# Gate and up products of a feed-forward block in Strassen's seven-product form

## The diff under test

The 24 chunks of hidden channels are paired into 12 quads for each half of the tokens. A quad takes two chunks by two groups of 512 tokens and splits the contraction into two halves of 512, which makes a 2x2 by 2x2 block product, for gate and for up. It is computed with seven block products of four matmuls instead of eight (Winograd's variant). The corners A, B, C, D of gate and of up lie in all eight banks.

VectorE makes the sums of weight blocks for the next quad (`w_sum`), subtracts between banks and copies (`w_pre`, `final`) and multiplies (`h_mult`). ScalarE copies banks aside (`m5_copy`, `corner_copy`), puts a negated bank into another bank (`z_copy`), onto which TensorE accumulates, and takes SiLU. The sums of token blocks are made once for each half, two by VectorE and three by GpSimd. Weights have two slots; the load of a quad is in two pieces, each waiting for products of the quad two before it. Eight of the sixteen tiles of `x1T` are transposed between the tiles of the first down stage, and down uses three pairs of banks in turn in place of four.

```diff
 def _down_bank(t, n):
-    return 2 * ((t + 2) % 4) + n
+    return (4, 2, 0)[(t % 8) % 3] + n
+
+
+GU_ORDER = ("M5g", "N2g", "M5u", "N2u", "M1g", "M3g", "Q4g", "M1u", "M7g", "N6g", "M3u", "Q4u", "M7u", "N6u")
+GU_A = {"g": 6, "u": 2}
+GU_B = {"g": 7, "u": 3}
+GU_C = {"g": 4, "u": 0}
+GU_D = {"g": 5, "u": 1}
+HO = tuple(range(0, 11)) + tuple(range(12, 23)) + (11, 23)
+
+
+def _gu_done(j, name):
+    return 14 * j + GU_ORDER.index(name) + 1
...
+    wslot = [at16("t_w0", o_X + 49152, 7168), at16("t_w1", o_xb + 16384, 7168)]
...
+    def xblk(kb, gi):
+        return x1T[:, 4 * kb:4 * kb + 4, TG * gi:TG * (gi + 1)]
+
+    x_form = {"M5": xblk(1, 1), "N2": xblk(0, 0), "M1": tx[0], "M3": tx[1], "Q4": tx[2],
+              "M7": xblk(1, 0), "N6": xblk(0, 1)}
+    w_at = {"M5": 0, "M3": 1, "Q4": 2, "N6": 3, "M7": 4, "N2": 5, "M1": 6}
+
+    def part(j, i):
+        o = D * ((1, 2, 0), (0, 1, 2))[j // NQ][i // 2] + TG * (i % 2)
+        return yb[:, o:o + TG]
+
+    def w_form(j, m, u):
+        o = 1024 * w_at[m] + 512 * u
+        return wslot[j % 2][:, o:o + 512]
...
         def wgu_load(j):
-            if j >= 4:
-                e.wait_ge(s_gu, 4 * (j - 4) + 4)
-            e.dma_start(
-                out=wgu[:, 2048 * (j % 4):2048 * (j % 4 + 1)].rearrange("p (w f) -> p w f", f=1024),
-                in_=wgu_d[j % HCN].rearrange("w p f -> p w f")).then_inc(s_wgu[j % 4], 16)
+            w = wslot[j % 2]
+            if j >= 2:
+                e.wait_ge(s_gu, _gu_done(j - 2, "Q4u"))
+            e.dma_start(out=w[:, 0:3072], in_=wgu_d[j % NQ][:, 0:3072]).then_inc(s_wgu[j % 2], 16)
+            if j >= 2:
+                e.wait_ge(s_gu, _gu_done(j - 2, "N6u"))
+            e.dma_start(out=w[:, 3072:4096], in_=wgu_d[j % NQ][:, 3072:4096]).then_inc(s_wgu[j % 2], 16)
+
+        def x_sums(hh):
+            e.wait_ge(s_x1T, 8 * (hh + 1))
+            if hh == 1:
+                e.wait_ge(s_gu, _gu_done(NQ - 1, "N6u"))
+            e.tensor_tensor(out=tx[2], in0=xblk(1, 0), in1=xblk(0, 0), op=ALU.subtract).then_inc(s_xp, 1)
+            e.wait_ge(s_xp, 3 * hh + 1)
+            e.tensor_tensor(out=xblk(1, 0), in0=xblk(1, 0), in1=xblk(1, 1), op=ALU.add).then_inc(s_xp, 1)
+            e.wait_ge(s_xt, 2 * hh + 2)
+            e.tensor_tensor(out=xblk(0, 1), in0=xblk(0, 0), in1=xblk(0, 1), op=ALU.add).then_inc(s_xp, 1)
 
         slab_load(0)
...
-            transposes(t - LAG)
+            if t < 8 + LAG:
+                transposes(t - LAG)
+
+        def product(j, name):
+            m, u = name[0:2], name[2]
+            if m == "M5":
+                bank, opens = GU_A[u], True
+            elif m == "N2":
+                bank, opens = GU_B[u], True
+            elif m == "M3":
+                bank, opens = GU_A[u], False
+            elif m == "Q4":
+                bank, opens = GU_B[u], False
+            elif m == "N6":
+                bank, opens = GU_D[u], False
+            else:
+                bank, opens = GU_C[u], False
+            w = w_form(j, m, 0 if u == "g" else 1)
+            x = x_form[m]
+            for kk in range(4):
+                mm = e.matmul(pb[bank], w[:, 128 * kk:128 * (kk + 1)], x[:, kk, :],
+                              start=(opens and kk == 0), stop=(kk == 3), skip_group_check=True)
+            mm.then_inc(s_gu, 1)
+
+        def quad(j):
+            hh, q = j // NQ, j % NQ
+            if q == 0:
+                e.wait_ge(s_x1T, 8 * (hh + 1))
+                if hh == 0:
+                    e.wait_ge(s_y1, 28)
+                else:
+                    e.wait_ge(s_y2, 15)
+            else:
+                e.wait_ge(s_silu, 4 * j)
+            e.wait_ge(s_wf, 3 * j + 2)
+            product(j, "M5g")
+            product(j, "N2g")
+            if q == 0:
+                if hh == 1:
+                    e.wait_ge(s_y2, 15)
+            else:
+                e.wait_ge(s_cp, 4 * j)
+            product(j, "M5u")
+            if q == 0 and hh == 1:
+                e.wait_ge(s_y2, 16)
+            product(j, "N2u")
+            e.wait_ge(s_w, 2 * j + 1)
+            e.wait_ge(s_wf, 3 * j + 3)
+            if q == 0:
+                e.wait_ge(s_xt, 2 * hh + 2)
+            product(j, "M1g")
+            product(j, "M3g")
+            if q == 0:
+                e.wait_ge(s_xp, 3 * hh + 1)
+            product(j, "Q4g")
+            e.wait_ge(s_w, 2 * j + 2)
+            product(j, "M1u")
+            if q == 0:
+                e.wait_ge(s_xp, 3 * hh + 2)
+            e.wait_ge(s_z, 2 * j + 1)
+            product(j, "M7g")
+            if q == 0:
+                e.wait_ge(s_xp, 3 * hh + 3)
+            product(j, "N6g")
+            product(j, "M3u")
+            product(j, "Q4u")
+            e.wait_ge(s_z, 2 * j + 2)
+            product(j, "M7u")
+            product(j, "N6u")
 
         for hh in range(2):
...
+            for q in range(NQ):
+                quad(NQ * hh + q)
             if hh == 0:
                 e.wait_ge(s_wd, 64)
-                e.wait_ge(s_x1T, NT)
             for tt in range(8):
                 t = 8 * hh + tt
                 for n in range(2):
-                    if tt >= 4:
-                        e.wait_ge(s_y2, 2 * (t - 4) + n + 1)
-                    for hc in range(HCN):
+                    if tt >= 3:
+                        e.wait_ge(s_y2, 2 * (t - 3) + n + 1)
+                    elif tt == 0 and n == 0:
+                        e.wait_ge(s_silu, 4 * NQ * (hh + 1))
+                    for i, hc in enumerate(HO):
                         if tt == 0 and n == 0:
-                            if hc == 0:
-                                e.wait_ge(s_h, 2 * HCN * (hh + 1) - 2)
-                            if hc == HCN - 1:
-                                e.wait_ge(s_h, 2 * HCN * (hh + 1))
+                            if i == 0:
+                                e.wait_ge(s_h, 4 * NQ * (hh + 1) - 4)
+                            if i == HCN - 2:
+                                e.wait_ge(s_h, 4 * NQ * (hh + 1))
                         mm = e.matmul(pb[_down_bank(t, n)],
                                       h[:, hc * 1024 + 128 * tt:hc * 1024 + 128 * (tt + 1)],
                                       wd[:, D * hc + TG * n:D * hc + TG * (n + 1)],
-                                      start=(hc == 0), stop=(hc == HCN - 1))
+                                      start=(i == 0), stop=(i == HCN - 1))
                     mm.then_inc(s_dn, 1)
+                if hh == 0 and tt < 4:
+                    transposes(8 + 2 * tt)
+                    transposes(9 + 2 * tt)
...
+        def m5_copy(j, i):
+            e.wait_ge(s_gu, _gu_done(j, "M5" + "gu"[i]))
+            if j == 0:
+                e.wait_ge(s_x1, 14)
+            elif j == NQ:
+                e.wait_ge(s_yst[0], 32)
+            else:
+                e.wait_ge(s_w, 2 * j - 1 + i)
+            e.activation(out=part(j, i), in_=pb[GU_A["gu"[i]]], func=AF.Copy, bias=0.0, scale=1.0).then_inc(s_p5, 1)
+
+        def corner_copy(j, i):
+            u = "gu"[i // 2]
+            e.wait_ge(s_gu, _gu_done(j, ("M3", "Q4")[i % 2] + u))
+            if j == 0:
+                e.wait_ge(s_x1, 15 + i // 2)
+            elif j == NQ:
+                e.wait_ge(s_yst[1 + i // 2], 48)
+            else:
+                e.wait_ge(s_fin, 4 * j - 3 + (1, 0, 3, 2)[i])
+                if i >= 2:
+                    e.wait_ge(s_h, 4 * j - 5 + i)
+            e.activation(out=part(j, 2 + i), in_=pb[(GU_A, GU_B)[i % 2][u]], func=AF.Copy,
+                         bias=0.0, scale=1.0).then_inc(s_cp, 1)
+
+        def z_copy(j, i):
+            u = "gu"[i]
+            e.wait_ge(s_gu, _gu_done(j, "M1" + u))
+            if i == 1 and j > 0:
+                e.wait_ge(s_h, 4 * j)
+            if j == 0:
+                e.wait_ge(s_y1, 30 + 2 * i)
+            elif j == NQ:
+                e.wait_ge(s_y2, 16)
+            e.activation(out=pb[GU_D[u]], in_=pb[GU_C[u]], func=AF.Copy, bias=0.0, scale=-1.0).then_inc(s_z, 1)
+
+        def silu(j, i, bank):
+            if j > 0:
+                e.wait_ge(s_h, 4 * (j - 1) + i + 1)
+            e.activation(out=sg[i], in_=pb[bank], func=AF.Silu, bias=0.0, scale=S_DEQ).then_inc(s_silu, 1)
...
+            for q in range(NQ):
+                j = NQ * hh + q
+                m5_copy(j, 0)
+                m5_copy(j, 1)
+                z_copy(j, 0)
+                corner_copy(j, 0)
+                silu(j, 0, GU_A["g"])
+                corner_copy(j, 1)
+                z_copy(j, 1)
+                silu(j, 1, GU_B["g"])
+                e.wait_ge(s_fin, 4 * j + 1)
+                silu(j, 2, GU_C["g"])
+                corner_copy(j, 2)
+                e.wait_ge(s_fin, 4 * j + 2)
+                silu(j, 3, GU_D["g"])
+                corner_copy(j, 3)
             for tt in range(8):
+                if hh == 0 and tt < 4:
+                    x1T_evict(8 + 2 * tt)
+                    x1T_evict(9 + 2 * tt)
                 rstd(NT + 8 * hh + tt)
...
```

(188 more changed lines are left out.)

## What the kernel has to compute

```python
qkv = query @ W_qkv.T + b_qkv               # q and v used, 16 heads
# Haar wavelet mix of q and v along the sequence, product, inverse
x  = layernorm(x + mix(q, v) @ W_out.T + b_out)
gate = x @ (w_gate / 127).T                 # w_gate, w_up: int8 range, 3072 x 1024
up   = x @ (w_up / 127).T
h    = silu(gate) * up                      # 3072 hidden channels
x  = layernorm(x + h @ (w_down / 127).T)    # w_down: 1024 x 3072
```

## Where the time went without the edit

| | |
|---|---|
| median of 3 executions | 723.48 us (721.86 to 828.07) |
| profiled execution | 719.16 us, slowest core's span 717.6 us |
| TensorE matmul busy | 680.7 us, 95% of the span, 3,200 matmuls |
| VectorE busy | 268.9 us, 37% |
| ScalarE busy | 146.7 us, 20% |
| chain that ended last | TensorE 93%, DMA 4% |
| of it gate and up (L329) / down (L347) | 46% / 23% |
| granted TensorE clock, 190 to 700 us | 1.00 |

### One profiled run, no edit

How to read it: one execution, slowest core, us unless ns; L and a number is a source line. 1 busy time by engine, 2 the same in 40 slices (tenths; PEclk the granted TensorE clock), 3 DMA queues, 4 the chain that set the end, 5 groups by cost and what they waited for, 6 DMA issues and landing times.

```text
span 717.6 us, 8656 instructions; the slowest of 8 cores (712.5 to 717.6 us)
## 1 busy us (share of the span) xinstructions
PE 680.7 (95%) x3200; PEld 309.7 (43%) x3200; DVE 268.9 (37%) x428; ACT 146.7 (20%) x251; POOL 66.1 (9%) x104
## 2 busy tenths in 40 slices
PE   0599999988999999999999999999999999999996
PEld 0144444434554444444444444444444444444442
DVE  0229687689982122111222324321122111123323
ACT  1333343402433211111111000111111111100000
POOL 3012211201001101101010000010101100000000
PEclk9789999998999999999999999999999999999999
DMA  8949999919106722122220111023222131000111
GB/s 218 310 110 194 178 206 210 218 34 183 20 1 235 258 66 88 60 89 84 63 89 30 58 59 58 31 90 88 80 68 89 58 89 60 2 29 35 55 58 59
DMA packets 27417, 71.89 MB, mean 100 GB/s; under 512 B 4208, under 2 KB 4208, under 8 KB 25840
## 3 DMA queue, kind: packets, MB, share of 16 engines
q0 software_dynamic: 19968, 50.34, 28.3%
q1 hardware_dynamic: 7408, 21.01, 8.7%
HBM read 53.51 MB, written 8.39 MB: 86 GB/s over the span
## 4 chain that ended last, share of the span: by engine, by line
PE 93%; DMA 4%; DVE 1%; issue 1%; SPq 0%; ACT 0%; DVEq 0%; ACTq 0%
PE pb L329 46%; PE pb L347 23%; PE pb L261 13%; PE pb L268 7%; DMA t_X<-x 4%; PE pb L247 2%; PE pb L281 1%; DVE t_bst L472 1%; SPq L156 0%; ACT L373 0%; DVE t_xbf L420 0%; DVE t_yb L491 0%; ACT t_rs L373 0%; SPq L154 0%; DVE t_mv L474 0%
## 5 line engine op out<-in xcount | busy, mean ns | idle before, releaser
L329 PE MATMUL pb<-t_x1T,t_wgu 128*128 128x512 bf16 x1536 | 332.5, 379 | 0.0
L329 PEld LDWEIGHTS pb<-t_x1T,t_wgu 128*128 128x128 bf16 x1536 | 150.1, 98 | 180.0
L347 PE MATMUL pb<-t_wd,t_h 128*128 128x512 bf16 x768 | 166.1, 379 | 0.0
L508 DVE TENSOR_TENSOR t_h<-pb,t_sg 128x512 bf16<-128x512 f32 x96 | 66.4, 692 | 260.4 <-PE pb L329 260.4
L347 PEld LDWEIGHTS pb<-t_wd,t_h 128*128 128x128 bf16 x768 | 75.1, 98 | 90.6
L399 ACT ACTIVATE t_sg<-pb 128x512 f32<-128x512 f32 x96 | 57.3, 597 | 255.2 <-PE pb L329 255.1
L261 PE MATMUL pb<-t_xbf,t_slab 128*128 128x512 bf16 x448 | 96.9, 379 | 0.0
L203 POOL DMA_DIRECT2D t_wgu<-wgu x48 | 34.1, 732 | 391.5 <-PE pb L329 391.5
L261 PEld LDWEIGHTS pb<-t_xbf,t_slab 128*128 128x128 bf16 x448 | 43.8, 98 | 52.9 <-issue 0.3
L268 PE MATMUL pb<-t_wo,t_mix 128*128 128x512 bf16 x256 | 60.2, 391 | 2.3 <-DVE t_yb L491 2.2
L519 DVE SCALAR_TENSOR_TENSOR t_yb<-pb,t_x1n 128x512 f32<-128x512 f32 x32 | 22.1, 692 | 97.6 <-PE pb L347 97.3
(11 more groups left out here) (44 smaller groups left out, 168.3 us busy)
## 6 DMA issues: line engine op xcount, KB each, us to landing
t_wgu<-wgu POOLq DMA_DIRECT2D x48, 512.0 KB, 3.7
t_xr<-xn SPq DMA_DIRECT2D x16, 512.0 KB, 9.3
t_xr<-bout POOLq DMA_DIRECT2D x16, 512.0 KB, 8.3
y<-t_yb SPq DMA_DIRECT2D x15, 512.0 KB, 2.6
t_wd<-wd POOLq DMA_DIRECT2D x4, 1536.0 KB, 6.8
t_X<-x SPq DMA_DIRECT2D x4, 1024.0 KB, 20.4
t_X<-x POOLq DMA_DIRECT2D x4, 1024.0 KB, 22.1
t_slab<-wq POOLq DMA_DIRECT2D x8, 256.0 KB, 11.6
```

Source lines behind the costliest of these rows:

```text
L329: mm = e.matmul(pb[bank], w[:, ws * 1024 + 128 * kk:ws * 1024 + 128 * (kk + 1)], x1T[:, kk * TOK + g * TG:kk * TOK + (g + 1) * TG], start= ...
L347: mm = e.matmul(pb[_down_bank(t, n)], h[:, hc * 1024 + 128 * tt:hc * 1024 + 128 * (tt + 1)], wd[:, D * hc + TG * n:D * hc + TG * (n + 1)], ...
L508: e.tensor_tensor(out=h[:, hc * 1024 + gi * TG:hc * 1024 + (gi + 1) * TG], in0=pb[2 * p + 1], in1=sg[:, TG * p:TG * (p + 1)], op=ALU.mult) ...
```

## A guess before measuring

The prediction took TensorE to bound the changed stretch: 723.5 us, less 41.6 for matmuls, plus 4 for quads, 5 for the two starts and 2.5 for sums in the projection's tail, gave 693 us, range 683 to 711.

## On the chip

The changed kernel took 694.23 us (median of 4 executions, 693.38 to 696.73) against 722.67 us. In the profiled executions the slowest core's span went from 717.6 to 695.2 us, and it is core 1 in both. These took 719.16 and 696.73 us, the second being the slowest of its four.

What follows compares the result with a forecast made beforehand.

Steps and rivals of the forecast that it cites:

- The forecast saving of 41.6 us on the matmuls: Gate and up stretch: 1,344 matmuls instead of 1,536, 192 fewer at 216 ns, saving 41.6 us on the path.
- The other engines' work: Each quad of 12.1 us: VectorE's estimated 10.0 us and ScalarE's 7.2 us both fit beside the matmuls.
- the first correction: Next quad's C bank: its first correction is done about 0.5 us before TensorE needs it, the others earlier.
- The allowance of 0.1 to 0.3 us for each quad: Quads' chains through all eight banks and tight weight loads: 0.1 to 0.3 us a quad, 4 us in all.
- The late weights: Weights' last piece landing after 7.4 us instead of 3.7: some 3 us in each of 24 quads, 72 us, 761 us total.
- The cost of starting the first half: First quad needs corrections from VectorE and ScalarE after statistics and a table load of 1.28 us: 3 us allowed.
- the sums in the tail of the output projection: Sums of token blocks and first weights cost VectorE about 5 us, of which 2 to 3 reach the path.
- The second half's start: Start of the second half of gate and up: 2 us allowed.

## Looking back

### Why the prediction was right, and which of its terms were not

**The cause.** The kernel is faster because TensorE does 192 matmuls fewer (56 instead of 64 in each of 24 quads, a quad being two chunks of hidden channels by two groups of 512 tokens) in a stretch that TensorE bounds. Before, 1,536 gate and up matmuls took 332.5 us, 216 ns each, with no idle time ahead of them. With seven products a quad takes 12.08 us, 56 times 216 ns, in the steady part of both halves. With one product of each seven computed twice, and all else as in the changed kernel, a quad took 13.82 us (64 times 216 ns) and the kernel 734.2 us instead of 694.2. The forecast saving of 41.6 us on the matmuls was right. About a third of it went back into the starts: the kernel with the doubled products does as many matmuls as the kernel before, which took 721.3 us beside it, and is 12.9 us slower.

**The other engines' work fits, as said.** The prediction put 10.0 us of VectorE and 7.2 us of ScalarE into a quad of 12.1 us from the durations of similar passes. The new passes between banks took 695 ns and 584 to 601 ns, as the old ones did. The prediction also followed the order of the instructions through a quad and found the first correction (the difference of two products that VectorE writes into the bank onto which TensorE then accumulates) ready 0.5 us before TensorE needs it; the trace has 0.53 us (ready at 301.96, needed at 302.49).

**The allowance of 0.1 to 0.3 us for each quad, 4 us in all, was too much.** On the slowest core TensorE's list of waits has nothing in a quad behind the first of each half. The late weights that the prediction named as the way to a slower kernel did not come: their last piece landed 3.0 us after its issue in the median, and VectorE never waited for it. The margin came from the shorter landing. VectorE began the sum 3.8 us after the issue and not the 4.3 us that the prediction had worked out, so the 3.7 us of the larger loads before, on which it relied, would have left 0.1 us. (Only 22 of the 24 quads load their weights behind another quad; the prediction's price for late weights counts 24.)

**The cost of starting the first half was the mis-sized term.** The prediction gave 3 us to VectorE's statistics and ScalarE's table load after the last projection tile, and 2 to 3 us more to the sums in the tail of the output projection. TensorE stood 12.0 us in the first quad on the slowest core (10.7 to 12.0 over the cores) and then ran its next sixteen matmuls at the lower clock, 5.98 us instead of 3.45. What failed is the step that counted VectorE's sums by their usual durations alone: the three sums on GpSimd, 4.1 to 4.3 us each, have no term in the prediction. They held VectorE. On every core three of its instructions took 1.73, 3.58 and 3.63 us instead of 0.80, 1.20 and 0.80, and they ended 0.5 to 1.1 us after GpSimd did. With GpSimd's sums moved to VectorE the kernel took 692.1 us and the wait fell to 6.7 to 9.4 us, with more work on VectorE; with them left out it took 687.7 us and the wait was 4.7 to 7.2 us; with VectorE's two sums left out too it took 685.6 us, and the wait was 2.2 to 4.8 us, with a median of 2.8 us. This last remainder is about the 3 us that the prediction had counted, but not for all of its reasons: the addition, the statistics, ScalarE's root for the norm, its copies and the correction are in it, while the table load of 1.28 us comes at 231.78, after TensorE has gone on. The second half's start was forecast at 2 us and waited 1.6 us.

**The balance on the slowest core of the profiled executions.** First half of gate and up: 96 matmuls fewer are 20.7 us, four tiles' transposes moved away 1.8 us, the wait of 12.0 us and the clock's 2.5 us against them: 8.0 us less, and its length fell from 167.55 to 159.74 us, 7.8 us. Second half: 20.7 less 1.6, 19.1 us, and it fell from 165.76 to 146.91 us, 18.9 us. The first down stage grew by 3.6 us, the transposes of eight tiles that it took over. That the forecast of 693 us lies so close to the measured 694.2 us is in part luck: a start of the first half that was some 9 us too cheap (12.0 us of wait and 2.5 us of lowered clock against the 3 and 2.5 us forecast) stood beside 4 us for quads that cost nothing. With these two put right the sum would be 698 us; the profiled execution took 696.7 us, and what separates it from the median was not isolated.

**The wait core by core.** The length of the first quad's wait goes with that of an earlier one. At the first transpose of the output projection TensorE waited 4.3 to 4.4 us on some cores and 2.6 to 2.7 us on the others (4.3 us on two of eight cores before the change, on six after it; no run isolates why). Cores of the same kind are to be compared:

| kernel | first quad's wait, cores with 4.3 us (us) | cores with 2.6 us (us) |
|---|---|---|
| changed kernel | 10.7 to 10.9 (6 cores) | 11.9 and 12.0 |
| GpSimd's three sums on VectorE | 6.7 to 7.1 (5 cores) | 8.0 to 9.4 (3 cores) |
| GpSimd's three sums left out | 4.7 to 5.5 (6 cores) | 7.2 and 7.2 |
| all five sums left out | 2.2 to 3.1 (5 cores) | 3.3 to 4.8 (3 cores) |

So leaving GpSimd's sums out shortens the wait by up to 6.1 us on the first kind, which is what the three held instructions lose, and by 4.8 us on the second.

**How the hold of VectorE looks in the rows.** Held were VectorE's sums of two SBUF tiles and its normalisations from SBUF to SBUF, when they began while GpSimd was inside a sum of its own; each lasted until 0.5 to 1.1 us after GpSimd's end. It was not a matter of the data: in the second half a sum of weight blocks of 0.69 us took 4.54 us beside a sum of token blocks. Not held, beside the same GpSimd instructions, were the statistics (1.27 us for two) and the additions of a bank and an SBUF tile (1.29 us for two), which took as long as elsewhere. The Trainium skill, page "SBUF — State Buffer", section "Who interferes with whom", says that VectorE and GpSimd share a pair of ports, and that whichever instruction comes first has the pair for its whole length while the other engine is blocked. It names as concerned VectorE's instructions in a mode with two ports, and those with two inputs in SBUF against a GpSimd instruction that reads SBUF, and as not concerned those with at most one input in SBUF outside such modes. The trace agrees, by the durations above; in which mode the normalisations ran, no row shows.

### What to carry to other kernels

A product form with fewer matmuls pays for every matmul saved where TensorE bounds the stretch and the other engines' passes for one block fit into its shorter time. Following one block's chain through all engines with durations from rows found the slack here to some tenths of a microsecond (0.5 forecast and 0.53 measured for the correction, 4.3 and 3.8 for the weights). Count the first block apart from the steady ones: there the preparation meets the tail of the stage before, and a long wait can cost the lowered clock as well (2.5 us behind 12.0 us here). Work put on GpSimd need not be free to VectorE: look at whether the two read SBUF in the same stretch, and compare an instruction's longest duration with its usual one.

### What the runs showed of the hardware that was not expected

GpSimd takes 4.05 to 4.33 us for a bf16 sum of 128x2048 from SBUF that VectorE makes in 1.20 us, and VectorE was held for what was left of that time: three short instructions lost 6.1 us. TensorE's clock also fell after waits much shorter than 12 us: after 4.7 us the windows granted 0.61 and 0.78 before 1.00, and after 3.4 us 0.71, 0.50 and 0.90. With all five sums left out it fell on the three cores that waited 3.3 to 4.8 us and stayed at 1.00 on the five that waited 2.2 to 3.1 us. After the 1.6 us wait of the second half the matmuls ran at full rate.
